# A least distance between row scatters and gathers on POOL, and a power of four columns where the static order leaves none

## The edit

The two calls of a tile become two steps of the static order, with new estimates (1.15 us for each, 3 us until the rows have landed; before, 2.5 us for the two and 2.5 until landed). Both passes of the list schedule keep the starts of two such calls at least 2.2 us apart, except in phase 0's scatters, so that other POOL steps can come between. Where the resulting order on POOL still has less than about 0.8 us of other steps between two calls, the program issues a power of 128 x 4 values into a spare tile ahead of the second one; each of these powers waits for the one before it. The order of steps on all engines can come out differently, since the schedule is made anew.

```diff
@@ -109,13 +115,13 @@
     "wquant": ("D0.85 D0.9 D0.5 P0.34 A0.25", [(3, 4)], 1),
     "prep": ("D1.3 G1.1 D0.15 A1.6 P0.57 A0.5 P0.8 D1.4 A0.2 D1.2", [(4, 5), (6, 7)], 2),
     "route": ("P0.23 D4.8", [(0, 1)], 1),
-    "scat": ("G2.55+2.5", [], 1),
+    "scat": ("G1.15 G1.15+3", [], 1),
     "wload": ("S1.3+4", [], 1),
     "zin": ("S0.5+2.7 P0.25 A0.38", [(1, 2)], 1),
     "hid": ("P0.92 A0.62", [(0, 1)], 1),
     "bias": ("D1.2 D1.2 D1.2 D1.2", [], 1),
     "res": ("P0.97 P0.97 A0.4 S0.5+3.2", [(0, 2)], 1),
-    "comb": ("G2.5+2.5 D0.75", [], 1),
+    "comb": ("G1.15 G1.15+3 D0.75", [], 1),
     "proj": ("D1.4 G1.1 D0.15 A1.6 P0.57 A0.55 P1 D0.68 P1<5 D0.68 G1.27 A0.6 D0.68 A0.6 D0.68 S2.6+4 P1<5 D0.68 P1<5 D0.68 G1.27 "
            "A0.6 D0.68 A0.6 D0.68 S2.6+4 P1.1<5 D0.68",
            [(4, 5), (6, 7), (8, 9), (16, 17), (18, 19), (26, 27)], 1),
...
@@ -135,6 +141,7 @@
                (36, 38)], TAILS),
 }
 SLACK = 0.1
+ROWS_APART, ROWS_CALL = 2.2, 1.15
 PASSES = 8
 
 
...
@@ -160,20 +167,20 @@
         if k == 0:
             return [("prep", u - 2, 9), ("heads", USES[u][1], 3) if USES[u][0] == 2 else ("xload", USES[u][1] - 2, 0)]
         if k == 3:
-            return [("scat", last_tile(OF_UNIT[u - ZR]), 0)] if u >= ZR else []
+            return [("scat", last_tile(OF_UNIT[u - ZR]), 1)] if u >= ZR else []
         if k == 6:
             return [("first", 0, 0)]
         return [("route", OF_UNIT[u] - 1, 1)] if k == 9 else []
     if stage == "route":
         if k == 0:
             return [("prep", PHASE[u].unit + j, 9) for j in range(PHASE[u].units)] + [("first", 0, 1)]
-        return [("comb", last_tile(u - 2), 1)] if u >= 2 else []
+        return [("comb", last_tile(u - 2), 2)] if u >= 2 else []
     if stage == "scat":
-        return [("route", OF_TILE[u], 1)]
+        return [("route", OF_TILE[u], 1)] if k == 0 else []
     if stage == "wload":
         return [("route", OF_BLOCK[u], 1), ("hid", u - WR, 0), ("split", NE - 1, 1)]
     if stage == "zin":
-        return [[("scat", last_tile(OF_PAIR[u]), 0), ("zin", u - ZP, 1)], [], [("hid", sum(PAIRS[u - ZH]) - 1, 0)] if u >= ZH else []][k]
+        return [[("scat", last_tile(OF_PAIR[u]), 1), ("zin", u - ZP, 1)], [], [("hid", sum(PAIRS[u - ZH]) - 1, 0)] if u >= ZH else []][k]
     if stage == "hid":
         return [[("zin", PAIR[u][0], 2), ("wload", u, 0)] + ([("res", *PAIR[u - HB])] if u >= HB else []), []][k]
     if stage == "bias":
...
@@ -247,6 +254,25 @@
     return plan, queues, before, after
 
 
+def moves_rows(stage, u, k):
+
+    return k < 2 and (stage == "scat" and OF_TILE[u] > 0 or stage == "comb")
+
+
+def pauses(rows):
+
+    out, between = set(), ROWS_APART
+    for _, stage, u, k, engine in rows:
+        if engine == "G":
+            if moves_rows(stage, u, k):
+                if between + ROWS_CALL < ROWS_APART - 0.25:
+                    out.add((stage, u, k))
+                between = 0.0
+            else:
+                between += float(STAGES[stage][0].split()[k].partition("<")[0][1:].partition("+")[0])
+    return out
+
+
 def to_the_end(plan, before, after):
 
     left = {}
...
@@ -280,6 +306,8 @@
             if k in plan[stage][1]:
                 ready = max(ready, sorted(bank_free.values())[plan[stage][1][k] - 1])
             start = max(ready, free[engine])
+            if moves_rows(stage, u, k):
+                start = max(start, free["R"])
             if start < 1e8 and (best is None or start < best[0] - SLACK or
                                 start < best[0] + SLACK and left[stage, u, k] > best[1]):
                 best = (start, left[stage, u, k], key, u, k)
...
@@ -288,6 +316,8 @@
         stage, _, engine = key
         steps, holds, ends = plan[stage]
         free[engine] = start + steps[k][1]
+        if moves_rows(stage, u, k):
+            free["R"] = start + ROWS_APART
         done[stage, u, k] = free[engine] + steps[k][2]
         if k in holds:
             bank_of[stage, u, k] = sorted(bank_free, key=lambda b: bank_free[b])[:holds[k]]
...
@@ -319,10 +349,14 @@
                     continue
                 known[key] = max([left[y] for y in then[x]], default=0.0) + plan[x[0]][0][x[2]][2]
             end = max(known[key], free[engine])
+            if moves_rows(*x):
+                end = max(end, free["R"])
             if best is None or end < best[0] - SLACK or end < best[0] + SLACK and start_of[x] > best[1]:
                 best = (end, start_of[x], key, x)
         end, _, key, x = best
         free[key[2]] = left[x] = end + plan[x[0]][0][x[2]][1]
+        if moves_rows(*x):
+            free["R"] = end + ROWS_APART
         del known[key]
         heads[key] -= 1
         if heads[key] < 0:
...
@@ -434,7 +468,8 @@
         bias = sb("bias", [128, BIAS], BF16)
         mk = sb("mk", [128, 4, 128], BF16)
         tri, ones = sb("tri", [128, 128], BF16), sb("ones", [128, 128], BF16)
-        small = sb("small", [128, SMALL + 18])
+        small = sb("small", [128, SMALL + 22])
+        spare = small[:, SMALL + 18:SMALL + 22]
         kth, iota = small[:, 0:KB], small[:, 80:88]
         b3, mixw, ffnw = small[:, 88:91], small[:, 91:92], small[:, 92:93]
         slots = small[:, 93:93 + EB]
...
@@ -1566,15 +1602,27 @@
                 e.tensor_tensor(P[:, n, :], P[:, n, :], last_row(n), ALU.subtract).then_inc(*p_split.step(n, "w"))
                 yield
 
+            paused = [0]
+
+            def pause(stage, t, k):
+
+                if (stage, t, k) in pause_at:
+                    n = paused[0]
+                    paused[0] += 1
+                    if n:
+                        w.wait_ge(*p_pause.at(n - 1, "p"))
+                    e.tensor_tensor(spare, one8[:, 0:4], mhalf, ALU.pow).then_inc(*p_pause.step(n, "p"))
+
             def scat(t):
                 f = OF_TILE[t]
                 i, q = t - PHASE[f].tile, t // 4
                 w.wait_ge(*d_route.at(f, "pos"))
                 filled(w, f)
                 for k in range(2):
+                    pause("scat", t, k)
                     e.indirect_dma_start(zd[f % 2], bass.IndirectOffsetOnAxis(ap=pos[:, f % 2, k, i:i + 1], axis=0),
                                          zb[:, q % ZR, i % 4, :], None).then_inc(s_slot[f % 2], 16)
-                yield
+                    yield
 
             def comb(t):
                 f = OF_TILE[t]
```

More of the change, by code:

```diff
@@ L27, with of @@
 SB = 128
-ORDER = [(1, (0, 1)), (1, (2, 3, 4)), (1, (5, 6, 7)), (2, (0, 1)), (2, (2, 3, 4)), (2, (5, 6, 7))]
+def of(mixture, *batches):
+    return [(mixture, b) for b in batches]
+ORDER = [of(1, 0, 1), of(1, 2, 3, 4), of(1, 5, 6, 7), of(2, 0, 1), of(2, 2, 3, 4), of(2, 5, 6, 7)]
 PHASES = len(ORDER)
-USES = [(m, b) for m, batches in ORDER for b in batches]
+USES = [x for uses in ORDER for x in uses]
 UNIT = {x: q for q, x in enumerate(USES)}
@@ L37, in __init__ @@
     def __init__(self, f):
-        self.units = len(ORDER[f][1])
+        self.units = len(ORDER[f])
         self.tiles, self.blocks = self.units * S // 128, (2 * self.units * S + NE * (SB - 1)) // SB
@@ L183, in follows @@
     if stage == "comb":
-        return [("res", PAIR[last_block(OF_TILE[u])][0], 3), ("comb", u - YR, 1)] if k == 0 else []
+        return [("res", PAIR[last_block(OF_TILE[u])][0], 3), ("comb", u - YR, 2)] if k == 0 else []
     if stage == "proj":
         if k == 0:
-            return [("comb", 4 * UNIT[1, u] + 3, 1), ("proj", u - 1, 5)]
+            return [("comb", 4 * UNIT[1, u] + 3, 2), ("proj", u - 1, 5)]
         if k == 3:
@@ L208, in follows @@
             return [("val", NB * NG - 1, 2)]
-        return [("comb", 4 * UNIT[2, u] + 3, 1), ("mxb", lane_before(u), 12)] if k == 0 else [("wquant", 0, 4)] if k == 11 else []
+        return [("comb", 4 * UNIT[2, u] + 3, 2), ("mxb", lane_before(u), 12)] if k == 0 else [("wquant", 0, 4)] if k == 11 else []
     if stage == "gated":
@@ L265, in forward @@
 def forward(plan, queues, before, left):
-    done, free, bank_free, bank_of, rows = {}, dict.fromkeys("SPDAG", 0.0), dict.fromkeys(POOL_BANKS, 0.0), {}, []
+    done, free, bank_free, bank_of, rows = {}, dict.fromkeys("SPDAGR", 0.0), dict.fromkeys(POOL_BANKS, 0.0), {}, []
     heads = dict.fromkeys(queues, 0)
@@ L310, in backward @@
             then[y].append(x)
-    left, free, known = {}, dict.fromkeys("SPDAG", 0.0), {}
+    left, free, known = {}, dict.fromkeys("SPDAGR", 0.0), {}
     heads = {key: len(queue) - 1 for key, queue in queues.items()}
@@ L479, in build @@
         d_bias = flow("d_bias", "z s p t q b")
-        p_split = flow("p_split", "w")
+        p_split, p_pause = flow("p_split", "w"), flow("p_pause", "p")
         t_prep = flow("t_prep", "z logits", 2)
@@ L511, in build @@
         rows, bank_of = timetable()
+        pause_at = pauses(rows)
         def flat(ap):
@@ L1586, in comb @@
                 for k in range(2):
+                    pause("comb", t, k)
```

(2 more changed lines are left out.)

## What the kernel has to compute

```python
def _L0_ffn_ref(x, router_w, router_b, W1, b1, W2, b2):       # a mixture: 8 experts, two for each row
    logits = jnp.einsum('bsd,de->bse', x, router_w) + router_b
    topk_scores, topk_idx = jax.lax.top_k(logits, 2)
    topk_gates = jax.nn.softmax(topk_scores, axis=-1)
    ...
    def expert_step(acc, params):
        h = jax.nn.relu(jnp.einsum('bsd,df->bsf', x, w1) + bb1)
        y = jnp.einsum('bsf,fd->bsd', h, w2) + bb2
        return (acc + y * c[..., None], None)
    ...

x = L0_attn_in_features                                        # 8 x 512 x 128
x = x + 0.5 * _L0_ffn_ref(_layernorm(x, axis=-1), L0_ffn_router_w, L0_ffn_router_b, L0_ffn_W1, L0_ffn_b1, L0_ffn_W2, L0_ffn_b2)
x = x + _L0_attn_ref(_layernorm(x, axis=-1), L0_attn_W_q, L0_attn_W_k, L0_attn_W_v, L0_attn_W_o)
x = x + 0.5 * _L0_ffn_ref(_layernorm(x, axis=-1), L0_ffn_router_w, L0_ffn_router_b, L0_ffn_W1, L0_ffn_b1, L0_ffn_W2, L0_ffn_b2)
x = x + 0.5 * _L1_ffn_ref(_layernorm(x, axis=-1), L1_ffn_weight, L1_ffn_bias)
x = x + _L1_attn_ref(_layernorm(x, axis=-1), L1_attn_rms_mix_w, L1_attn_rms_ffn_w, L1_attn_Wg, L1_attn_bg, L1_attn_Wv, L1_attn_bv, L1_attn_Wd, L1_attn_bd, L1_attn_W_gate, L1_attn_W_up, L1_attn_W_out)
x = x + 0.5 * _L1_ffn_ref(_layernorm(x, axis=-1), L1_ffn_weight, L1_ffn_bias)
```

## Baseline

| what | value |
|---|---|
| median of 3 runs | 966.22 us (961.71 to 972.06) |
| the profiled execution: its own time, its span | 971.14 us, 969.4 us |
| PE matmul busy | 835.4 us (86%) |
| DVE busy | 618.1 us (64%) |
| ACT busy | 552.2 us (57%) |
| POOL busy | 511.2 us (53%) |
| scatters on POOL, x128 | 125.8 us, mean 983 ns |
| gathers on POOL, x128 | 125.0 us, mean 977 ns |
| queue of the indirect DMAs: packets, MB, share of 16 engines | 8192, 16.79, 5.9% |
| HBM read, written | 87.37 MB, 40.37 MB |
| chain that ended last, by engine | PE 51%, SPq 13%, DVE 12%, POOL 8%, issue 5%, DMA 5%, ACT 5% |

### Profiler output for the unedited kernel

One profiled execution on the slowest core, in us unless ns is written; L12 is line 12 of the kernel. 1 busy time (PEld: TensorE's weight loads), 2 busy tenths in 40 slices (PEclk: granted clock), 3 DMA queues, 4 the chain that ended last, 5 costly groups with the idle time before them and its releaser, 6 DMA issues.

```text
span 969.4 us, 23012 instructions
## 1 busy us (share of the span) xinstructions
PE 835.4 (86%) x7489; PEld 614.0 (63%) x7489; DVE 618.1 (64%) x1918; ACT 552.2 (57%) x1221; POOL 511.2 (53%) x714
## 2 busy tenths in 40 slices
PE   2179979899999899899998999899979998956993
PEld 2179979866565565465655565568979896534562
DVE  7550262267768687879876867795323645798657
ACT  2145535535667477576755575677545657536942
POOL 6627445557324237776332387754377525865333
PEclk9999979989999999999998999999998999977997
DMA  9878757776343324543424263522756550110001
GB/s 309 308 265 253 204 145 215 211 222 187 104 133 91 99 80 131 152 119 111 127 69 130 57 172 107 153 76 83 204 175 187 155 151 28 44 34 14 1 1 43
DMA packets 117270, 129.65 MB, mean 134 GB/s; under 512 B 14883, under 2 KB 84643, under 8 KB 117030
## 3 DMA queue, kind: packets, MB, share of 16 engines
q1 hardware_dynamic: 108966, 111.39, 39.0%
q0 software_dynamic: 8192, 16.79, 5.9%
HBM read 87.37 MB, written 40.37 MB: 132 GB/s over the span
## 4 chain that ended last, share of the span: by engine, by line
PE 51%; SPq 13%; DVE 12%; POOL 8%; issue 5%; DMA 5%; ACT 5%; ACTq 0%; DVEq 0%; POOLq 0%
PE bank L701 46%; PE bank L713 5%; SPq L659 4%; POOL yg L1587 4%; SPq L682 3%; SPq L671 3%; DMA Qs<-q_scratch 3%; POOL z_scratch L1575 2%; SPq L646 1%; DMA yg<-y_scratch,pos 1%; ACT zb L1377 1%; ACT P L1459 1%; SPq L647 1%; DVE sm_m L1213 1%; SPq L624 1%
## 5 line engine op out<-in xcount | busy, mean ns | idle before, releaser
L1213 DVE TENSOR_REDUCE sm_m<-bank 128x4 f32<-128x512 f32 (+2 forms) x320 | 206.5, 684 | 59.9 <-PE bank L701 59.6
L1459 ACT ACTIVATE P<-bank 128x512 f32<-128x512 f32 x320 | 176.8, 598 | 61.9 <-PE bank L701 60.3
L1609 POOL TENSOR_SCALAR_AFFINE_SELECT P<-P 128x256 f32<-128x256 f32 (+1 forms) x320 | 116.1, 373 | 164.2 <-ACT P L1459 160.0
L701 PE MATMUL bank<-w2r,hb 128*128 x1360 | 189.4, 284 | 0.0
L701 PE MATMUL bank<-zt,wt 128*128 128x128 f32 x1360 | 183.1, 286 | 1.3 <-issue 1.1
L701 PEld LDWEIGHTS bank<-zt,wt 128*128 128x128 f32 x1360 | 167.6, 198 | 10.9 <-issue 7.0
L701 PEld LDWEIGHTS bank<-w2r,hb 128*128 128x128 f32 x1360 | 167.8, 194 | 3.1 <-issue 1.3
L1575 POOL DMA_INDIRECT z_scratch<-zb,pos x128 | 125.8, 983 | 76.5 <-DVE pos L1137 41.7
L1418 ACT ACTIVATE hb<-bank 128x512 f32<-128x512 f32 x170 | 101.3, 596 | 90.6 <-PE bank L701 89.8
L1587 POOL DMA_INDIRECT yg<-y_scratch,pos x128 | 125.0, 977 | 44.9 <-issue 32.2
L701 PE MATMUL bank<-P,Va 128*16 128x512 f32 (+3 forms) x1024 | 89.9, 440 | 0.0
(11 more groups left out here) (218 smaller groups left out, 1347.9 us busy)
## 6 DMA issues: line engine op xcount, KB each, us to landing
wt<-w_scratch SPq DMA_DIRECT2D x170, 256.0 KB
zin<-z_scratch SPq DMA_DIRECT2D x82, 128.0 KB, 3.2
y_scratch<-yt SPq DMA_DIRECT2D x82, 128.0 KB
q_scratch<-qpart SPq DMA_DIRECT2D x48, 128.0 KB
k_scratch<-kpart SPq DMA_DIRECT2D x48, 128.0 KB
Ks<-k_scratch SPq DMA_DIRECT2D x64, 96.0 KB
Qs<-q_scratch SPq DMA_DIRECT2D x64, 96.0 KB
z_scratch<-P SPq DMA_DIRECT2D x6, 512.0 KB, 5.4
```

Of the source, the lines that this page charges most:

```text
L701: return e.matmul(o, lhs, rhs, start=start, stop=stop, **kw)
L1213: e.tensor_reduce(to, of, AX.X, ALU.max, negate=True).then_inc(*d_max.step(i, f"m{s_}"))
L1459: e.activation(P[:, (2 * i + s_) % PR, :], shared("scor", i, 0, s_), ACT.Exp, scale=SCALE).then_inc(*a_sc.step(i, f"e{s_}"))
L1609: e.affine_select(out=v, in_=v, compare_op=ALU.is_ge, fill=0.0, base=0, channel_multiplier=-1, pattern=pattern).then_inc(*p_sc.step(i, f"m ...
```

## Timing with the edit

| | median, us | lowest to highest | span of the profiled execution |
|---|---|---|---|
| before | 966.35 (10 runs) | 961.71 to 972.06 | 969.4 |
| after | 994.6 (10 runs) | 989.3 to 1003.21 | 997.1 |

The ratio is 1.03, with a 95% interval of 1.0261 to 1.0339. The change costs 28 us.

What follows compares the result with a forecast made beforehand. PE, busy 86%, was taken to bound the middle, so POOL's delays count only where PE or the tail waits for rows. 966 + 15 - 1 = 980 us, 8 times in 10 between 956 and 1004.

Steps and rivals of the forecast that it cites:

- both of its terms: Whole kernel: 15 us added by exposed delays of indirect calls, 1 us saved by splitting each pair into two steps.
- The step that failed: Chain that ends last: only gathers counted as delayed, 35 us in all, a little under half exposed, 15 us.
- 7 us for phase 0's gathers: Before the first projection: seven steps between gathers at 0.95 us each, while PE still has feed-forward blocks to do.
- 28 us for the gathers near the end: Gathers up to those of 752 and 843.65 us: some thirty calls, 28 us if all were exposed.
- The argument that POOL has room: POOL, busy 53% of the span, has room for some 110 to 120 us more; only waits of PE or tail count.
- The cost of one power: POOL, between two back-to-back calls: the second starts 2.21 us after the first instead of 1.25, 0.95 us more.
- The number of powers: POOL: nearly all 256 calls follow another directly, judged from issue ending their idle time; about half get a power.
- 1 us to splitting a tile's pair of calls in two steps: On the chain: a causal mask or power can slip in 1.25 us earlier, worth about 1 us with many pauses.
- strongest counter-case: DMA engines: spread calls land rows and score loads sooner, PE's attention gaps shrink, near 950 us; over 1% faster: 0.19.

Runs made afterwards that it cites:

- powers at the head only: The changed kernel's order with powers only among phase 1's scatters and phase 0's gathers (37 of 147): 980.46 us, ratio 1.0142 to before.
- at the end only: The changed kernel's order with powers only among phase 5's scatters and the gathers of phases 4 and 5 (32 of 147): 966.48 us, ratio 0.9995 to before.

## Review

### Why the prediction was wrong

It forecast 980 us, within 956 to 1004; the kernel took 994.6. The direction was right, and the size was not: 14 us were forecast where 28 came, and the sum erred in both of its terms.

**The main cause is the powers that keep calls apart on POOL, and above all the 22 among phase 1's scatters.** With the new order and no powers the kernel took 957.5 us, so the 147 powers cost 37 us. With powers among phase 1's scatters alone it took 975.7 us: 18 of the 37. Fifteen more, among phase 0's gathers, made it 980.5; 32 powers among phase 5's scatters and the gathers of phases 4 and 5 cost 9.0 us by themselves (966.5 us). The other 78 were not run alone; by subtraction, 37.1 - 23.0 - 9.0, about 5 us are left for them if the costs add up. In the profiled execution with powers among phase 1's scatters alone the cost of these 22 is 11.9 us, 11.0 of it idle time of PE, less than the 18.2 us of the medians; where the rest falls in the other executions is not shown.

**The step that failed: scatters were put at nothing.** The prediction looked for exposed calls only among the gathers on the chain that ended last. It counted 7 us for phase 0's gathers and 28 us for the gathers near the end, and took a little under half of these 35 us, 15. There the size was about right: 4.8 us at phase 0's gathers and 9.0 at the end, 13.8 together, though the 9.0 include 12 powers among phase 5's scatters, which it did not count. What it left out are the scatters of phase 1, 18.2 us. They ran for 29.1 us before and 53.1 after. The chain that ended last before the change goes through PE's blocks of phase 0 at that time, not through them. Only a run in the same order shows their slack: without powers it is 20.6 us from phase 1's last scatter to the first activation of its hidden rows, and 11.0 with powers, where everything waits for the scatter. So 9.6 us of slack lay there, the burst's last call came 23.2 us later, and the blocks 13.5 us later. PE stood idle for 16.8 us (2.5 without powers), because a buffer was free, and the scattered rows were readable, only when the last scatter had landed. PE's busy time from 108 to 140 us fell from 26.32 us before the change to 13.75, and the granted clock in that stretch from 0.93 to 0.63.

**What was lost there was not absorbed.** The argument that POOL has room, at 53% of the span, is true as an average: POOL's busy time rose by 168.5 us (110 to 120 were forecast) and the kernel by 28. In the stretch that counted it has none: POOL is busy for 28.86 of 32 us. With powers among phase 1's scatters and phase 0's gathers, the attention began 17.5 us later than with none and the last gather came 19.3 us later. Elsewhere the room was real: with the order kept, three of the eleven bursts grew by over 5 us with powers, phase 1's scatters by 22.9, phase 0's gathers by 13.6 and phase 3's scatters by 9.9. The other eight grew by 0.9 to 4.1.

**Where the powers' cost shows on PE.** The profiled executions without and with the 147 powers differ by 38.4 us in span. PE is idle for 19.4 us more (151.1 against 131.7), and its same 7489 matmuls are busy for 19.0 us more (846.0 against 827.0; the profile models their ends). One part of the busy time is the clock: with PE's busy time weighed by the granted clock in stretches of 2 us, 29.2 us are lost to it against 21.0. After the idle stretch at 113 to 130 us the clock was at 0.50, and four transposes took 1.11 us that had taken 0.60 before it. The other part are the attention's products of `P` and `Va`, which wait for the causal masks on POOL. They are busy for 100.4 us against 89.1, though one takes as long (440 and 436 ns), so they overlap less, and PE is idle for 4.4 us before them, nearly all of it for a mask, where it never was. With powers at the head only, or at the end only, they stay at 89.5 us with no idle time. So these 15.7 us point to the 78 powers that were not run alone. That is more than the 5 us which the medians leave for them, and no run isolates it. The prediction has no term for the clock or for the masks.

**The cost of one power was nearly right.** 0.95 us was forecast for each call that is kept apart, and 1.06 measured: the power takes 1.04 us, and the call behind it takes 1.03 us in place of 0.95. The number of powers, about half of the calls, was near too, 147 of 256, though the reading behind it was off: idle time that ended with "issue" was taken to mean that nearly all calls follow another directly, and in the timeline of the kernel before 194 of 256 do.

**The order was worth ten times what it was given.** The prediction granted 1 us to splitting a tile's pair of calls in two steps. With the split and its new estimates alone the kernel took 971.8 us, ratio 1.0039 with an interval that holds 1, so they gain nothing that shows. But the distance in the schedule takes it down to 957.5 us, 9.6 us below the 967.1 of the kernel before in the same runs. The prediction's strongest counter-case, 950 us, came close to this order without powers, but by luck: its mechanism, that rows land sooner and PE's gaps shrink, accounts for little of it in the traces. DVE waited 28.7 us for gathered rows before, 20.5 in the new order without powers and 49.3 with them. PE, though, was idle for 134.0 us before and 131.7 in the new order without powers, while its matmuls were busy for 835.4 and 827.0 us. So 8.4 of the 10.7 us between these two profiled executions are shorter matmuls, and 7.9 of them are the granted clock (0.967 on average against 0.959; 21.0 us lost to it against 28.9). What in the order keeps the clock up is left open.

**The powers without the order would have been far worse.** 189 powers put into the old order gave 1115.3 us, 148 more. There a square root stands on POOL behind phase 1's scatters, DVE waits for it 53.0 us, and PE for a further 22.4 through ACT. Its input was ready at 75.33 us, and it starts at 127.27, right at the end of the call that started at 126.20. The Trainium skill, "PSUM — Partial Sum Buffer", section "Engine vs sequencer instructions", says that the queues of ScalarE, VectorE and GpSimdE are strict first in, first out. By that rule the trace agrees. In the new order that square root stands inside the burst, at 78.64 us. So the new order did a large part of the work of making the powers bearable; a forecast that adds their time up on a fixed order is no guide to either kernel.

**When rows are there.** Phase 1's last scatter is shown on POOL until 127.05 us (126.02 + 1.03), and ACT, which waited for its landing, starts at 128.43. The Trainium skill, "Perfetto Trace Analysis", section "DMA Instruction — SWDGE (GPSIMD)", says that the profiler's end of such a call is the writing of its last descriptor, and not the end of the data's movement. The trace agrees.

### What to carry to other kernels

When a step inside a burst gets longer, compare the growth of the whole burst with the slack behind its last member, for each burst by itself. The slack is the time from the last member to the first work that needs it, less what the way between them takes. Here 23 us of growth met 10 us of slack at one of eleven bursts, and that one made half of the powers' cost; the chain that ended last before the change did not show it, because slack that is used up only afterwards is on no chain. And in a scheduler, a spacing rule and a filler that enforces it are two changes: the rule alone, at the one distance that was run, gained 1%, the filler cost 4%, so try the rule without the filler. When two orders of the same work differ in time, compare PE's idle time and its busy time apart: here the gain of the order was mostly in the second.

### What the runs showed that had not been expected

- An indirect call that follows another operation on POOL takes longer, 1.01 to 1.03 us, than one that follows a call, 0.95, while the idle time before it is shorter, 0.20 us against 0.30. The two nearly cancel.
- A power of 128 x 4 values costs POOL 1.04 us, more than an indirect call of 64 KB costs it (0.95). 147 of them are 155.1 us.
- DVE's busy time rose by under 2 us beside 147 powers on POOL: 617.9 us after, 616.2 with none of them.
- 189 powers in an order not made for them cost 148 us, while 147 in one made for them cost 37: 0.78 us and 0.25 us each. The powers' own time is the same, 1.05 us on average in both.
